# Local attention of a fused eight-stage kernel: tokens tiled by batch, the score sums of three neighbours in 32-column strips, recurrence biases in PSUM

**Trace summary.** How to read it: one execution, slowest core, us unless ns; L and a number is a source line. 1 busy time by engine, 2 the same in 40 slices (tenths; PEclk the granted TensorE clock), 3 DMA queues, 4 the chain that set the end, 5 groups by cost and what they waited for, 6 DMA issues and landing times. The chain is left out here.

```text
span 1697.2 us, 28619 instructions
## 1 busy us (share of the span) xinstructions
PE 1542.8 (91%) x10754; PEld 1103.0 (65%) x10754; DVE 759.1 (45%) x2445; ACT 636.0 (37%) x2046; POOL 129.7 (8%) x179
## 2 busy tenths in 40 slices
PE   7999889879999899999999986779999999866995
PEld 5666556537777666666666662558888888654663
DVE  2777867655445333333333328123333333565223
ACT  2211221135555344444444430223444444523442
POOL 0000000000000000000000001630000000003662
PEclk9999998789999999999999985779999999966998
DMA  4000000000000300000000000120000000001113
GB/s 147 1 1 1 0 1 0 1 0 1 1 1 1 112 6 6 6 7 6 6 6 6 6 7 1 38 73 20 26 21 20 27 14 2 1 1 45 43 43 92
DMA packets 35905, 33.81 MB, mean 20 GB/s; under 512 B 3548, under 2 KB 29624, under 8 KB 35640
## 3 DMA queue, kind: packets, MB, share of 16 engines
q1 hardware_dynamic: 27816, 20.37, 4.1%
q0 software_dynamic: 3840, 7.41, 1.4%
q10 hardware_dynamic: 4112, 4.19, 0.8%
HBM read 24.07 MB, written 7.90 MB: 19 GB/s over the span
## 5 line engine op out<-in xcount | busy, mean ns | idle before, releaser
L886 PE MATMUL gspare<-identb 128*128 128x512 bf16 x829 | 220.4, 378 | 0.0
L1567 PE MATMUL spare<-identb 128*128 128x128 bf16 x3166 | 218.3, 219 | 0.0
L1567 PEld LDWEIGHTS spare<-identb 128*128 128x128 bf16 x3166 | 202.0, 103 | 4.3
L288 PE MATMUL sc<-headsel,prod 128*128 128x128 f32 x1024 | 160.8, 310 | 0.7 <-DVE prod L433 0.7
L288 PEld LDWEIGHTS sc<-headsel,prod 128*128 128x128 f32 x1024 | 139.2, 213 | 25.6 <-issue 23.3
L898 PEld LDWEIGHTS pre_r<-hist,gru_w 128*128 128x128 f32 x512 | 77.0, 188 | 97.6 <-DVE hist L997 96.7
L990 DVE TENSOR_TENSOR_SCAN narg<-reset,pre_n 128x16 f32<-128x16 f32 x256 | 47.9, 187 | 199.8 <-ACT reset L951 199.8
L951 ACT ACTIVATE reset<-pre_r,cols 128x8 f32<-128x8 f32 x256 | 68.6, 268 | 182.7 <-PE pre_r L898 182.7
L1618 DVE TENSOR_TENSOR_SCAN targ<-gates,pairs 128x16 f32<-128x16 f32 x256 | 49.1, 192 | 140.8 <-ACT gates L1577 140.8
L886 PEld LDWEIGHTS gspare<-identb 128*128 128x128 bf16 x829 | 81.9, 110 | 41.2
L1537 PEld LDWEIGHTS s_pre<-s,wT 128*128 128x128 f32 x512 | 77.0, 190 | 40.9 <-ACT s L1580 40.2
(11 more groups left out here) (386 smaller groups left out, 2530.1 us busy)
## 6 DMA issues: line engine op xcount, KB each, us to landing
w<-in_L_ffn_W SPq DMA_DIRECT2D x1, 2048.0 KB, 10.6
raw<-in_L_ffn_wg SPq DMA_DIRECT2D x8, 256.0 KB, 2.9
raw<-in_L_ffn_wu SPq DMA_DIRECT2D x8, 256.0 KB, 2.7
raw<-in_L_ffn_wd SPq DMA_DIRECT2D x8, 256.0 KB, 2.6
wqkv<-in_L_attn_Wqkv SPq DMA_DIRECT2D x1, 1536.0 KB, 6.3
hrow<-htok SPq DMA_DIRECT2D x16, 64.0 KB, 1.5
frow<-ytok SPq DMA_DIRECT2D x16, 64.0 KB, 1.5
f_back<-frow SPq DMA_DIRECT2D x4, 256.0 KB, 3.5
```

The costliest lines, as they stand in the source:

```text
L288: mm = nc.tensor.matmul(sc[:, :, :, :].rearrange("p i j h -> p (i j h)"), prod[u % 2][:, j, P * i:P * i + P], headsel[:, P - 2 * k:2 * P - ...
L886: nc.tensor.matmul(spare[:, :, :], n.identb[:, :], n.identb[:, :].unsqueeze(1).broadcast_to([P, 4, P]), start=True, stop=True)
L1567: nc.tensor.matmul(spare[:, 0:P], n.identb[:, :], n.identb[:, :], start=True, stop=True)
```

**Starting point.**

| what | us |
|---|---|
| three runs timed: median (lowest to highest) | 2005.93 (1702.71 to 2014.29) |
| the profiled execution: its own time, its span | 1698.99, 1697.2 |
| its mean granted clock of TensorE | 0.932 |
| TensorE busy, in the span | 1542.8 (91%) |
| VectorE busy | 759.1 (45%) |
| ScalarE busy | 636.0 (37%) |

**Task.**

```python
def local(x, ax, WQ_w, WQ_b, WK_w, WK_b, WV_w, WV_b, WO_w, WO_b):   # nh, d = 16, 64
    q = (x @ WQ_w + WQ_b).reshape(Bx, Lx, nh, d)
    k = (x @ WK_w + WK_b).reshape(Bx, Lx, nh, d)
    ak = (ax @ WK_w + WK_b).reshape(Bx, 1, nh, d)
    av = (ax @ WV_w + WV_b).reshape(Bx, 1, nh, d)
    pad_k = jnp.pad(k, ((0, 0), (1, 1), (0, 0), (0, 0)))
    k_shift = jnp.stack([pad_k[:, t:Lx + t] for t in range(3)], axis=3)
    K = jnp.concatenate([akb, k_shift], axis=3)      # akb, avb: ak, av broadcast over tokens
    V = jnp.concatenate([avb, k_shift], axis=3)
    scores = jnp.einsum('blhd,blhjd->blhj', q, K) / jnp.sqrt(jnp.float32(d))
    alphas = jax.nn.softmax(scores, axis=-1)
    att = jnp.einsum('blhj,blhjd->blhd', alphas, V).reshape(Bx, Lx, nh * d)
    return att @ WO_w + WO_b

def gru_step(h, inp):                                  # 256 steps, carry = the condition vector
    xr_t, xz_t, xn_t = inp                             # x @ W_ir + b_ir, x @ W_iz + b_iz, x @ W_in + b_in
    r = jax.nn.sigmoid(xr_t + h @ W_hr)
    z = jax.nn.sigmoid(xz_t + h @ W_hz)
    n = jnp.tanh(xn_t + r * (h @ W_hn + b_hn))
    h_new = (1.0 - z) * n + z * h
    return (h_new, h_new)

x = x + linear_attention(local(x, cond, ...))
x = x + top1_ffn(gru(cond, x, ...))
x = x + diff_attention(gated_scan(cond, x, ...))
x = x + top2_ffn(modulated(x, cond, ...))
```

**Change tried.** The local attention is rewritten. Tokens are ordered by batch (a copy of x in that order, xB), in 4 groups of two batches (512 tokens); a step is one group by one block of 128 features, 32 steps in all. Only the three neighbours' products are formed, one [128, 512] operation each. Their head sums are matmuls with the selection matrix (32 columns) as the weights and the product as the moving tile; neighbour j writes partitions 32(j+1) to 32(j+1)+31 of one PSUM bank, and the eight blocks of a group accumulate there. The scores with the condition key are one pair of matmuls a group, from Wq times the condition key, computed once; the condition value goes through the output weights once, and its part of the output is one pair of matmuls a group. The scores of a group are copied out and transposed, one softmax and one split serve all 16 heads, and the weighted part runs 10 steps behind the score part, on a ring of 12 keys. In the GRU scan the four biases are rank-1 matmuls that are accumulated into the PSUM tiles, so that the three activations take none; 12 wide filler matmuls are issued ahead of the stage's first wait.

```diff
--- before.py
+++ after.py
-                    out = n.xT[:, :].rearrange("p (i t b) -> p b i t", i=2, b=B)[:, 2 * g:2 * g + 2]
-                    nc.scalar.activation(out, turn[g % 2][:, :, :].rearrange("p (b i) t -> p b i t", i=2),
+                    nc.scalar.activation(n.xB[:, 512 * g:512 * g + 512], turn[g % 2][:, :, :].rearrange("p i t -> p (i t)"),
                                          ACT.Copy).then_inc(x_kept, 1)
...
-    HALF = TOK // 2
-    HB = HALF // P
-    SH = B
-    KW = HALF + 2 * SH
-    UNITS = 2 * NC
-    J = 4
+    J = 3
+    GB = 2
+    W = GB * T
+    NG = B // GB
+    STEPS = NG * NC
+    LAG = NC + 2
+    NK = LAG + 2
+    R = 32
+    HR = HEADS
+    SCALE = float(HD) ** -0.5
...
+        headsel = sb("headsel", [P, 2 * R])
+        pick = sb("pick", [2 * 3 * HR, J, NC, 2, HD], BF16)
...
+        qb = [sb(f"qb{i}", [P, W]) for i in range(3)]
+        kb = sb("kb", [P, NK, GB, T + 2])
+        prod = [sb(f"prod{i}", [P, J, W]) for i in range(2)]
+        sc_sb = sb("sc_sb", [P, W])
...
+        pj = [ps(f"pj{i}", [P, W]) for i in range(2)]
+        bc = [ps(f"bc{i}", [P, W]) for i in range(2)]
+        sc = ps("sc", [P, W])
+        y_ps = ps("y_ps", [P, W])
+        tok = ps("tok", [P, W])
+        tr = ps("tr", [2 * 3 * HR, 2, W], BF16)
...
+                def project(s, i):
+                    if s >= STEPS:
+                        return
+                    g, c = divmod(s, NC)
+                    k = 2 * s + i
+                    if k >= 2:
+                        pe.wait_ge(proj_kept, k - 1)
+                    w = (wq, wk)[i]
+                    nc.tensor.matmul(pj[k % 2][:, :], w[:, P * c:P * c + P], n.xB[:, W * g:W * g + W],
+                                     start=True, stop=True).then_inc(proj_done, 1)
...
+                def cond_values():
+                    for c in range(NC):
+                        mm = nc.tensor.matmul(y_ps[:, 16 * c:16 * c + 16], wo[:, c, :],
+                                              avZ[:, c, :, :].rearrange("p b h -> p (b h)"), start=True, stop=True)
+                    mm.then_inc(wav_done, 1)
+
+                def cond_keys():
+                    pe.wait_ge(wq_kept, 2)
+                    for c in range(NC):
+                        rhs = akZ[:, c, :, :].rearrange("p b h -> p (b h)")
+                        nc.tensor.matmul(tok[:, 16 * c:16 * c + 16], wqT[:, c, :], rhs, start=True, stop=True)
+                        mm = nc.tensor.matmul(tok[0:1, P + 16 * c:P + 16 * c + 16], n.cols[:, ROWS["bq"][0] + c:ROWS["bq"][0] + c + 1],
+                                              rhs, start=True, stop=True)
+                    mm.then_inc(gq_done, 1)
...
+                def scores(s, j):
+                    if s >= STEPS:
+                        return
+                    g, c = divmod(s, NC)
+                    if j == 0 and c == 0 and g >= 1:
+                        pe.wait_ge(sc_kept, GB * g)
+                    pe.wait_ge(prod_v, J * s + j + 1)
+                    at = R * (j + 1)
+                    mm = nc.tensor.matmul(sc[at:at + R, :], headsel[:, R - 2 * c:2 * R - 2 * c], prod[s % 2][:, j, :],
+                                          start=(c == 0), stop=(c == NC - 1))
+                    if j == J - 1:
+                        mm.then_inc(score_done, 1)
+
+                def cond_scores(g):
+                    if g == 0:
+                        pe.wait_ge(gq_kept, 1)
+                    for i in range(GB):
+                        b = GB * g + i
+                        mm = nc.tensor.matmul(sc[0:R, T * i:T * i + T], gq[:, b, :], n.xB[:, T * b:T * b + T],
+                                              start=(i == 0), stop=(i == GB - 1))
+                    mm.then_inc(group_scored, 1)
...
+                def turn_scores(g):
+                    pe.wait_ge(sc_kept, GB * (g + 1))
+                    if g == 0:
+                        pe.wait_ge(gcol_kept, 1)
+                    else:
+                        pe.wait_ge(p0_kept, g)
+                    for i in range(4):
+                        mm = nc.tensor.transpose(tok[:, P * i:P * i + P], sc_sb[:, P * i:P * i + P], n.ident[:, :])
+                    mm.then_inc(sc_turned, 1)
...
+                def turn_probs(g):
+                    pe.wait_ge(parts_done, g + 1)
+                    if g >= 1:
+                        pe.wait_ge(turned_kept, g)
+                    for i in range(4):
+                        nc.tensor.transpose(tr[:, 0, P * i:P * i + P],
+                                            parts[:, J * i:J * i + 2, :, :].rearrange("p j k r -> p (j k r)"), n.identb[:, :])
+                        nc.tensor.transpose(tr[0:3 * HR, 1, P * i:P * i + P],
+                                            parts[:, J * i + 2, :, :].rearrange("p k r -> p (k r)"), n.identb[:, :])
+                    for i in range(4):
+                        mm = nc.tensor.transpose(tok[0:HEADS, P * i:P * i + P], prob0[:, i, :], n.ident[:, :])
+                    mm.then_inc(turned, 1)
+
+                def spread_probs(u, j):
+                    if not 0 <= u < STEPS:
+                        return
+                    g, c = divmod(u, NC)
+                    k = J * u + j
+                    if j == 0 and c == 0:
+                        pe.wait_ge(turned_kept, g + 1)
+                    if k == 0:
+                        pe.wait_ge(const_a, 10)
+                        pe.wait_ge(av_kept, 2)
+                    if k >= 2:
+                        pe.wait_ge(term_done, k - 1)
+                    k0 = 2 * 3 * HR if j < 2 else 3 * HR
+                    nc.tensor.matmul(bc[k % 2][:, :], pick[0:k0, j, c, :, :].rearrange("r h d -> r (h d)"),
+                                     probT[0:k0, j // 2, :], start=True, stop=True).then_inc(spread, 1)
+
+                def project_out(u):
+                    if not 0 <= u < STEPS:
+                        return
+                    g, c = divmod(u, NC)
+                    if c == 0:
+                        if g >= 1:
+                            pe.wait_ge(y_kept, g)
+                        else:
+                            pe.wait_ge(wav_kept, 1)
+                        pe.wait_ge(p0_kept, g + 1)
+                        for i in range(GB):
+                            nc.tensor.matmul(y_ps[:, T * i:T * i + T], av_wo[:, GB * g + i, :], p0T[:, T * i:T * i + T],
+                                             start=(i == 0), stop=False)
+                    pe.wait_ge(att_done, u + 1)
+                    nc.tensor.matmul(y_ps[:, :], wo[:, c, :], att[u % 2][:, :], start=False,
+                                     stop=(c == NC - 1)).then_inc(y_part, 1)
...
-                for u in range(UNITS):
-                    scores(u + 1, 0)
-                    for i in range(HB - 1):
-                        scores(u + 1, i + 1)
-                        spread_probs(u, i)
-                    project(u + 3, 0)
-                    spread_probs(u, HB - 1)
-                    project(u + 3, 1)
-                    if u >= 1:
-                        project_out(u - 1, 1)
-                    for i in range(2, 5):
-                        project(u + 3, i)
-                    project_out(u, 0)
-                    if u + 1 < UNITS:
-                        turn_probs(u + 1)
-                project_out(UNITS - 1, 1)
...
+                for s in range(STEPS + LAG + 1):
+                    u = s - LAG
+                    project(s + 2, 0)
+                    spread_probs(u, 0)
+                    project(s + 2, 1)
+                    spread_probs(u, 1)
+                    project_out(u - 1)
+                    spread_probs(u, 2)
+                    if s == 1:
+                        cond_values()
+                    if s == 2:
+                        cond_keys()
+                    if s == 3:
+                        turn_cond_values(0)
+                        cond_bias()
+                    if s == 4:
+                        turn_cond_values(1)
+                    if s % NC == 0 and 1 <= s // NC <= NG:
+                        turn_scores(s // NC - 1)
+                    scores(s, 0)
+                    scores(s, 1)
+                    scores(s, 2)
+                    if s % NC == NC - 1 and s < STEPS:
+                        cond_scores(s // NC)
+                    if s % NC == 1 and 1 <= s // NC <= NG:
+                        turn_probs(s // NC - 1)
...
+                def keep_projections(s):
+                    if s >= STEPS:
+                        return
+                    c = s % NC
+                    if s >= 3:
+                        act.wait_ge(prod_v, J * (s - 2))
+                    act.wait_ge(proj_done, 2 * s + 1)
+                    nc.scalar.activation(qb[s % 3][:, :], pj[0][:, :], ACT.Identity,
+                                         bias=bq8[:, c:c + 1], scale=SCALE).then_inc(proj_kept, 1)
...
+                    if s >= NK:
```

(209 more changed lines are left out.)

291 lines of the change are left out of this document (107 added, 184 removed).

**Predicted.** VectorE was to bound the local attention at 5.5 us a step, TensorE just behind at 5.3. From 1699 us, less 105 (local attention) and 15 (GRU activations), 1579, say 1580 us; range 1530 to 1890.

**After the run.** The kernel now needs 9.0% more time.

The changed kernel took 1854.54 us (median of ten runs, 1835.55 to 1873.69), the kernel before 1700.98 us in the same comparison (ten runs, 1697.13 to 2014.29): slower, ratio 1.0902 with a 95% interval of 1.0865 to 1.0939. Three of those ten runs of before took 2006 to 2014 us; the ratio leaves them out.

What follows compares the result with a forecast made beforehand.

Steps and rivals of the forecast that it cites:

- The local attention saves 105 us: Local attention loop: about 230 us instead of 338, so 105 us saved.
- VectorE takes over the bound at 5.5 us a step: Local attention, step of 512 tokens: VectorE's eight operations at 684 ns take 5.5 us, TensorE 5.3; 32 steps 176 us.
- The 96 wide score matmuls cost 64 us: Local attention: 96 score matmuls of 512 columns replace 1024, at 668 ns each, 64 us if run one after another.
- The activations without a bias save an estimated 0.06 us a step, 15 us: GRU scan: activations shorter by up to 0.09 us, part lost to filler; 0.06 us by 256 steps, 15 us.
- the fillers eat a third: GRU scan: TensorE's unchanged filler ends nearly where the next step's load starts, eating part of the 0.09 us saving, leaving 0.06.
- The GRU keeps its clock: GRU scan: higher clock assumed in the 1580 us forecast; a median with the lower clock would be near 1890 us.
- the fillers ahead of it make a fall less likely: Before the GRU scan: filler issued ahead makes TensorE's lower clock, some 300 us, less likely.
- a TensorE that is less busy in the local attention: VectorE-bound local attention lowers TensorE's clock, a scan stays on it: 300 us given back, 1880 us; slower 0.05.

**Why the prediction was wrong: the clock of the GRU scan.**

The main cause: the change moved the GRU's gate biases into matmuls that contract one row, four in each group of 16 steps instead of one, and at these TensorE's granted clock falls from 1.00 (2.4 GHz) to 0.50 (1.2 GHz) and stays there until the scan ends. The mean granted clock of the whole kernel was 0.774 or less in every launch of the changed kernel. Each step then takes 2.8 to 3.2 us instead of 1.53, and the scan 705 us instead of 430. With the same four matmuls spanning 128 rows the clock stayed at 1.00 and the kernel took 1543.32 us instead of 1854.54; with zeros in 127 of the 128 rows it took 1543.76.

The steps of the prediction, one by one:

- *The local attention saves 105 us, as VectorE takes over the bound at 5.5 us a step, with TensorE just behind at 5.3.* The saving is right. The GRU begins 114 us earlier, and with only this part of the change the kernel took 1577.4 us, 122 us less than the kernel before. That VectorE is the bound is not shown: in two steps of the middle, 10.10 us long, TensorE was busy for 9.88 us and VectorE for 9.79.
- *The 96 wide score matmuls cost 64 us, at 668 ns each, and a wide projection the same.* Two errors cancelled here, and that was luck. An f32 matmul leaves two records in the trace, and 668 ns is the mean of one record. The 64 records of the projection in the kernel before are 32 matmuls with 36.9 us of busy time, 1.15 us each, and its 1024 score records are 512 matmuls. By an estimate from these rows, at 1.15 us the 96 score matmuls would have cost 111 us and TensorE would have needed about 8.1 us a step; over 32 steps that is 84 us more than 5.5 us each, most of the saving. But the three score matmuls of a step write different 32-column strips, and together they took 1.06 us; all 96 took 35.5 us.
- *The activations without a bias save an estimated 0.06 us a step, 15 us.* The mechanism is right, the size was off. They take 178 ns instead of 268, and a step takes 1.53 us instead of 1.68 while the clock is at 1.00. I took only the z gate's 90 ns and let the fillers eat a third. The tanh is on the chain too and went from 291 to 202 ns, and the step became 0.15 us shorter. Where the clock stayed up, the scan's first to last step took 394 us instead of 430: 36 us, not 15.
- *The GRU keeps its clock; the fillers ahead of it make a fall less likely.* This is the step that failed, and it decided the sign. The prediction had the price nearly right (some 300 us, 1880 us in all) but gave it one chance in twenty, and tied it to a TensorE that is less busy in the local attention. The changed kernel's clock did sink to 0.58 in the drain of that stage, but it was 1.00 in the linear attention behind it and in the first 50 us of the scan. With the new local attention and the old GRU the clock in the GRU was 1.00 throughout; with the old local attention and the new GRU it was 0.50 from the third group on, and the kernel took 1974.88 us. All the kernels in whose traces the clock fell had the fillers ahead of the scan. The measured 1854.54 us lies under the stated high end of 1890 only because that end allowed for a launch at the lower clock.
- What I did not price at all is the form of the bias matmuls. I counted TensorE's time and asked only whether it was busy. Doubling the fillers beside the bias matmuls did not keep the clock up either (1878.94 us).

The Trainium skill, page TensorE: Matmul & The Clock Gate, section "What's actually happening", says that a monitor sets the share of clock pulses by how busy the PE has been recently. The two levels agree with the trace, 1.00 and 0.50. But TensorE's row shows it busy for the whole of the scan on both sides of the fall (655.5 of 655.5 us behind it), so the busy time of the profile does not tell which level is granted here. What changed the level was how many rows the bias matmuls span.

What stays open: whether the few rows themselves bring the clock down, or the longer steps that come with them. The steps with two one-row matmuls took 1.75 us and those with two of 128 rows 1.55. Open is also why the clock does not come back during the scan.

The launches of the kernel before at 2006 to 2014 us are likely the same kind of fall. One more, of 2014.23 us, has its mean granted clock on record, 0.755 against 0.926 to 0.931 for the launches near 1700 us. The size hints at when it came. All 256 steps at the changed kernel's mean of 2.94 us at the lower clock, instead of 1.68, would be some 320 us more, an estimate, and these launches took 305 to 314 us more; by this the clock was down from near the start of the scan. Whether the kernel's single one-row matmul a group set it off is not shown, as no trace of such a launch was taken.

**What to carry to other kernels.**

A busy TensorE row does not promise the higher clock: before a matmul that contracts one row goes into a loop that keeps its clock up with fillers, look whether the loop's bound would survive half the clock, and after it look at the granted clock of that stretch first. To add a bias through PSUM, let the matmul span all 128 rows, with zeros below the bias; it cost no more time here (1543.76 us against 1543.32 with the bias spread over the rows), and less than the one-row form even within a step. Where a change has two independent parts, time each alone: here one saved 122 us and the other lost 275. Before a mean of a profile's row is used as a price, count the program's own instructions: here an f32 matmul was two records, and the price was off by almost half.

**What the runs showed of the hardware that was not expected.**

- One-row matmuls do not bring the clock down at one fixed place, and in these few traces it fell sooner where they were denser: with two to a step in two steps of a group it fell in the first, second or third group in the three traces; with one to a step in four steps, in the thirteenth; with one to a group, in none of the two traces. The kernels with one to a group also have the longer steps of 1.68 us, so the two are not told apart there.
- At the lower clock a step's matmuls and four fillers take 2.8 us, with TensorE's row busy all the time, and the clock does not rise for the 655 us up to the scan's end.
- A bias matmul of 128 rows was not dearer than one of one row, but cheaper: the steps with two of them took 1.55 us instead of 1.75.
- Three f32 matmuls of 512 columns into different 32-column strips took 1.06 us together, about what one full-width f32 matmul of 512 columns takes alone (1.02 to 1.13 us in the timeline). The Trainium skill, page TensorE: Matmul & The Clock Gate, section "Measured speedup vs the span model", has 2.38 times for three column tiles; the trace agrees in kind. The comparison here is with a full-width matmul, as no run has the three in one strip.
- A bias operand costs an activation of 8 columns 90 ns (268 against 178 ns). The Trainium skill, page ScalarE: Activation LUTs, section "What ACT_TABLE_LOAD costs", says about 93 ns for each such operand; the traces agree.
